# Attention steps: TensorE's preparation pieces between the two score pairs

### Which function is being tuned?

```python
x: (4, 512, 128); 16 heads of 8; E = 8 experts, top 2
mod = (silu(c) @ wmod) -> sa, ca, ga, sb, cb, gb          # per batch row
h = layernorm(x) * (1 + ca) + sa
# attention of h
q, k = l2_normalize(layernorm(h) @ w_q), l2_normalize(layernorm(h) @ w_k);  v = h @ w_v
resonance  = 0.5 + 0.5 * tanh((q @ k.T - 0.27) * 15)
modulation = resonance * gate_q * gate_k                  # gates: 0.25 + 0.75 * sigmoid(q @ g)
x = x + ga * ((modulation @ v) @ w_o + b_o)
h = layernorm(x) * (1 + cb) + sb
# experts: logits = h @ Ws + bs, the best 2 of 8, softmax weights
x = x + gb * sum_of_2(weight * ((silu(h @ Wg[e]) * (h @ Wu[e])) @ Wd[e]))
```

### Which lines change?

Score pairs are issued by separate calls, and the pieces of a step, with its filler matmul, stand between them; the values follow the second pair. The transposes of q and k become two pieces in two steps, and those of `hn` stand behind the values of step 0. The steps at which pieces stand move, the filler matmuls in the steps go from 42 to 22, and the 8 of the sums (`HEAT_SUMS`) and one ahead of the first scores are gone. ScalarE takes its copies of pieces between the two tanh, but for the last operand; VectorE and GpSimd work in an order that follows.

```diff
-    GATE_STEP, TURN_STEP, OPERAND_STEPS, SUMS_STEP = 8, 9, (12, 13, 14, 15), 5
+    H_STEP, QKV_STEPS, SUMS_STEPS = 0, (2, 3, 4, 5), (8, 6, 6, 6)
+    GATE_STEP, TURN_STEPS, OPERAND_STEPS = 8, (10, 11), (12, 13, 14, 15)
+    FIRST_STEPS = (1, 6, 9)
-    HEAT_SUMS = 2
-    PROJ_STEPS = (0, 2, 2, 1)
-    H2T_STEPS = (0, 6, 6, 3)
-    LOGIT_STEPS = (0, 8, 8, 5)
-    RANK_STEPS = (0, 14, 11, 7)
-    TURN_W_STEPS = (0, 13, 11, 8)
-    HEAT_STEPS = (5, 6, 7, 8, 9, 10, 11, 12, 14)
-    HEAT_LAST = (1, 2, 3, 4, 5, 6, 7, 8, 9, 10, 11, 12, 13, 14, 15)
+    PROJ_STEP = 1
+    H2T_STEPS = (0, 7, 7, 5)
+    LOGIT_STEPS = (0, 9, 9, 7)
+    RANK_STEPS = (0, 15, 13, 9)
+    TURN_W_STEPS = (0, 12, 12, 8)
+    HEAT_STEPS = ((6, 7, 9, 12, 14), (8, 12, 14), (8, 11, 14), (2, 3, 4, 6, 8, 10, 11, 12, 13, 14, 15))
-    FIRST_STEPS = (1, 4, 5)
...
@@ ScalarE
                         a.activation(tanh[:, n % 4], S[:, pr], ACT.Tanh, bias=-THRESHOLD * SHARPNESS,
                                      scale=SHARPNESS).then_inc(tanh_ready, 1)
-                    if b == 0 and s in FIRST_STEPS:
-                        operand(0, 1 + FIRST_STEPS.index(s))
+                        if pr == 0 and b == 0 and s in FIRST_STEPS:
+                            operand(0, 1 + FIRST_STEPS.index(s))
+                        if pr == 0 and more and s in TURN_STEPS:
+                            turned_qk(b + 1, TURN_STEPS.index(s))
+                        if pr == 0 and more and s in OPERAND_STEPS[:3]:
+                            operand(b + 1, OPERAND_STEPS.index(s))
+                    if more and s == OPERAND_STEPS[3]:
+                        operand(b + 1, 3)
...
@@ TensorE
             def prep_gate(b):
                 pe.wait_ge(gqe_ready, b + 1)
                 transposes(("gate", b), lambda tt: gqe[:, tt])
                 r = claim("csum", b)
-                heat(r[:], HEAT_SUMS)
...
-            def scores(b, s):
+            def scores(b, s, pr):
...
             for b in range(B):
-                more = b + 1 < B
                 for s in range(STEPS):
-                    scores(b, s)
+                    scores(b, s, 0)
+                    for name, *key in pieces(b, s):
+                        piece(name, *key)
+                    if s in HEAT_STEPS[b]:
+                        mm(AV[:], zeros[:], warm[:], start=False, stop=False)
+                    scores(b, s, 1)
                     if b == s == 0:
                         heat(AV[:], HEAT_START[3])
                     if s > 0:
                         values(b, s - 1)
-                        if s in (HEAT_STEPS if more else HEAT_LAST):
-                            mm(AV[:], zeros[:], warm[:], start=False, stop=False)
                     elif b > 0:
                         values(b - 1, STEPS - 1)
-                    if s == 0 and more:
-                        prep_x(b + 1)
...
-                    if more and s in OPERAND_STEPS:
-                        prep_operand(b + 1, OPERAND_STEPS.index(s))
+                    if s == H_STEP and b + 1 < B:
+                        prep_hn(b + 1)
```

More of the change, by code:

```diff
@@ L343, in adaln_block, with pieces @@
         operand_uses(0, 0)
+        def pieces(b, s):
+            more = b + 1 < B
+            if more and s == H_STEP:
+                yield "h", b + 1
+            if b >= 1 and s == PROJ_STEP:
+                yield "wo", b - 1
+            if more and s in QKV_STEPS:
+                yield "qkv", b + 1, QKV_STEPS.index(s)
+            if b == 0 and s in FIRST_STEPS:
+                yield "operand", b, 1 + FIRST_STEPS.index(s)
+            if s == SUMS_STEPS[b]:
+                yield "gate", b
+            if b >= 1 and s == H2T_STEPS[b]:
+                yield "h2T", b - 1
+            if b >= 1 and s == LOGIT_STEPS[b]:
+                yield "logit", b - 1
+            if more and s in TURN_STEPS:
+                yield "turn", b + 1, TURN_STEPS.index(s)
+            if b >= 1 and s == RANK_STEPS[b]:
+                yield "rank", b - 1
+            if more and s in OPERAND_STEPS:
+                yield "operand", b + 1, OPERAND_STEPS.index(s)
@@ L344, in adaln_block @@
         for b in range(B):
-            more = b + 1 < B
             for s in range(STEPS):
-                if s == 0 and more:
[L348 to L369, removed]
-                if more and s in OPERAND_STEPS:
-                    operand_uses(b + 1, OPERAND_STEPS.index(s))
@@ L372, in adaln_block @@
+                for name, *key in pieces(b, s):
+                    if name == "operand":
+                        operand_uses(*key)
+                    elif name == "turn":
+                        use(("qT", "kT")[key[1]], key[0])
+                    else:
+                        use(name, *key)
+                    if name == "gate":
+                        use("csum", b)
+                    if name == "h":
+                        use("hn", b + 1)
         use("wo", B - 1)
@@ L576, in _ @@
             unit_qk(1)
-            norm(2, 0)
             pool.wait_ge(mod_ready, 1)
@@ L583, in _ @@
             gated(1)
+            norm(2, 0)
             norm(2, 1)
@@ L587, in _ @@
             weights(3)
-            weights(4)
             norm2(0)
             squares(2, 0)
+            weights(4)
             squares(2, 1)
+            weights(5)
             second_rows(0)
-            weights(5)
             unit_qk(2)
-            norm(3, 0)
             weights(6)
             gated(2)
+            norm(3, 0)
             norm(3, 1)
+            residual(1)
             weights(7)
-            residual(1)
             store_rows(0, (0,))
-            weights(8)
             norm2(1)
             squares(3, 0)
+            weights(8)
             squares(3, 1)
+            weights(9)
             second_rows(1)
-            weights(9)
             unit_qk(3)
@@ L667, in full, with turned_qk @@
                 return R[:, ring_bank(*key)]
[L669 to L678, removed]
+            def turned_qk(b, a):
+                r = full(("qT", "kT")[a], b)
+                if b >= 1:
+                    act.wait_ge(ring_full, USE[("k", b - 1, QUADS - 1)] + 1)
+                if b == 0:
+                    act.wait_ge(spread_ready, 1)
+                nc.scalar.activation(qkT_hi[:, a], r[:], ACT.Copy).then_inc(hi_ready, 1)
             def operand(b, i):
@@ L709, in _ @@
             gates(0)
-            turned_qk(0)
+            turned_qk(0, 0)
+            turned_qk(0, 1)
             operand(0, 0)
@@ L1128, in _ @@
             prep_xnT(1)
+            prep_operands(0, 1)
             prep_qkv(1, 0)
-            prep_operands(0, 1)
             mod_gates(0, fT[:].rearrange("p (b d) -> p b d", d=D), h2T[:])
@@ L1138, in _ @@
             prep_qkv(1, 3)
+            weights(1)
             prep_operands(0, 2)
-            weights(1)
+            prep_rn(1)
+            prep_dots(1)
             prep_gqt(0)
             prep_operands(0, 3)
-            prep_rn(1)
-            prep_dots(1)
-            norms_center(2)
             weights(2)
@@ L1148, in _ @@
             prep_lo(1)
+            norms_center(2)
+            prep_operands(1, 0)
             norms_h(2)
             norms_h_stats(2)
-            prep_operands(1, 0)
-            norms_hn(2)
             for i in range(QUADS - 1):
                 value_operand(1, i)
+            prep_operands(1, 1)
             value_sums(1)
-            prep_operands(1, 1)
+            norms_hn(2)
+            prep_operands(1, 2)
             weights(3)
-            for i in range(2, QUADS):
-                prep_operands(1, i)
+            prep_operands(1, 3)
             for b in range(1, B - 1):
@@ L1166, in _ @@
                 value_operand(b, QUADS - 1)
+                post_x1(b - 1)
                 prep_qkv(b + 1, 0)
+                post_center(b - 1)
+                prep_qkv(b + 1, 1)
+                post_norm(b - 1)
+                prep_qkv(b + 1, 2)
                 weights(n)
[L1169 to L1173, removed]
                 prep_qkv(b + 1, 3)
                 weights(n + 1)
-                prep_gqt(b)
                 prep_rn(b + 1)
                 prep_dots(b + 1)
+                prep_gqt(b)
                 post_h2(b - 1)
-                if b + 2 < B:
-                    norms_center(b + 2)
                 weights(n + 2)
@@ L1184, in _ @@
                 post_logit(b - 1)
+                choose(b - 1)
                 prep_lo(b + 1)
-                choose(b - 1)
+                if b + 2 < B:
+                    norms_center(b + 2)
+                prep_operands(b + 1, 0)
                 if b + 2 < B:
@@ L1189, in _ @@
                     norms_h_stats(b + 2)
-                else:
+                for i in range(QUADS - 1):
+                    value_operand(b + 1, i)
+                if b + 2 == B:
                     ranks(b - 1)
+                prep_operands(b + 1, 1)
+                if b + 2 == B:
                     addresses(b - 1)
```

(75 more changed lines are left out.)

### Where does the old version spend its time?

The page is one execution under the profiler, slowest core; times in us unless marked ns, Lnnn a source line. Parts: engine busy times, 40 slices in busy tenths (PEclk is TensorE's granted clock), DMA queues, the critical chain, the costliest instruction groups (busy, mean ns, idle before and its releaser), DMA issues.

```text
span 302.4 us, 6181 instructions
## 1 busy us (share of the span) xinstructions
PE 263.9 (87%) x1788; PEld 161.8 (54%) x1803; DVE 199.1 (66%) x666; ACT 187.7 (62%) x309; POOL 137.3 (45%) x179
## 2 busy tenths in 40 slices
PE   2789799999999999999998999889999999999600
PEld 1364444334544344544333422378899999999500
DVE  7879766975589896886836355197764545545246
ACT  2262587999678998688995689633444554554200
POOL 6210923581154436349774117523677554454500
PEclk9999999999999999999999999999999999999955
DMA  5300063011101001001111001122233332200083
GB/s 120 108 1 0 2 165 96 0 48 50 41 7 47 24 6 57 25 23 34 37 54 57 24 7 50 46 65 72 73 108 94 93 84 66 60 30 37 35 285 140
DMA packets 19928, 17.93 MB, mean 59 GB/s; under 512 B 4233, under 2 KB 16585, under 8 KB 19897
## 3 DMA queue, kind: packets, MB, share of 16 engines
q1 hardware_dynamic: 15656, 11.75, 14.1%
q0 software_dynamic: 2272, 4.72, 4.4%
q10 hardware_dynamic: 1968, 1.07, 1.2%
HBM read 10.75 MB, written 6.78 MB: 58 GB/s over the span
## 4 chain that ended last, share of the span: by engine, by line
PE 62%; DVE 19%; ACT 7%; issue 7%; DMA 2%; POOL 0%; POOLq 0%; DVEq 0%; ACTq 0%
PE AV L1366 13%; PE S L1353 8%; PE R L1504 7%; ACT tanh L721 5%; PE AV L1491 3%; PE R L1336 3%; PE S L1472 3%; PE R L1315 3%; PE R L1301 3%; PE S L1477 2%; PE S L1473 2%; PE S L1474 2%; PE S L1476 2%; PE S L1475 2%; PE R L1491 2%
## 5 line engine op out<-in xcount | busy, mean ns | idle before, releaser
L721 ACT ACTIVATE tanh<-S 128x1024 f32<-128x1024 f32 x128 | 123.4, 1027 | 24.5 <-PE S L1353 23.9
L1366 PE MATMUL AV<-tanh,gvz 128*32 128x512 f32 x512 | 68.4, 605 | 0.3 <-issue 0.3
L1353 PE MATMUL S<-QA,KA 32*128 32x512 f32 x256 | 51.7, 489 | 4.2 <-ACT tanh L721 3.0
L632 POOL DMA_INDIRECT yrows<-proj,qkT x39 | 37.5, 960 | 34.8 <-DVE proj L1273 31.6
L748 ACT ACTIVATE sg<-S 128x344 f32<-128x344 f32 x39 | 17.9, 458 | 42.4 <-PE S L1477 42.4
L1264 DVE SCALAR_TENSOR_TENSOR hid<-sg,qkT,S 128x344 f32<-128x344 f32 x39 | 22.3, 572 | 30.0 <-ACT sg L748 29.7
L558 POOL DMA_INDIRECT xrows<-h2x,addr x32 | 31.3, 980 | 23.0 <-DVE h2x L1028 13.8
L1504 PE MATMUL R<-wd,hidT 128*128 (+1 forms) x234 | 32.6, 275 | 0.0
L1353 PEld LDWEIGHTS S<-QA,KA 32*128 32x128 f32 x256 | 21.6, 181 | 18.3 <-ACT tanh L721 11.8
L485 POOL TENSOR_TENSOR rstd<-ve,mhalf 128x4 f32<-128x4 f32 x12 | 12.5, 1045 | 41.2 <-DVE ve L820 41.1
L1504 PEld LDWEIGHTS R<-wd,hidT 128*128 128x128 f32 (+1 forms) x234 | 29.2, 191 | 0.2 <-issue 0.2
(11 more groups left out here) (200 smaller groups left out, 541.7 us busy)
## 6 DMA issues: line engine op xcount, KB each, us to landing
qkT<-xrows SPq DMA_DIRECT2D x39, 66.0 KB, 1.9
wraw<-in_L_ffn_Wg SPq DMA_DIRECT2D x8, 172.0 KB, 2.4
wraw<-in_L_ffn_Wu SPq DMA_DIRECT2D x8, 172.0 KB, 2.2
xin<-in_L_attn_x SPq DMA_DIRECT2D x4, 256.0 KB, 3.2
wd<-in_L_ffn_Wd SPq DMA_DIRECT2D x8, 128.0 KB
room<-yrows SPq DMA_DIRECT2D x4, 256.0 KB, 4.4
gvz<-yrows ACTq DMA_DIRECT2D x4, 256.0 KB, 5.1
out_x<-xin SPq DMA_DIRECT2D x4, 256.0 KB, 2.0
```

The costliest lines, as they stand in the source:

```text
L632: pool.indirect_dma_start(yrows, bass.IndirectOffsetOnAxis(ap=xg.bitcast(I32)[:, j % XRING, D:D + 1], axis=0), yv[:, j % YRING], None).the ...
L721: a.activation(tanh[:, n % 4], S[:, pr], ACT.Tanh, bias=-THRESHOLD * SHARPNESS, scale=SHARPNESS).then_inc(tanh_ready, 1)
L1353: last = mm(S[:, pr, u], KA[r0:r0 + 32, i, kt * P:(kt + 1) * P], QA[r0:r0 + 32, i, :], start=True, stop=True)
L1366: last = mm(AV[32 * lane:32 * lane + 32, :], gvz[:, kt, i, lane], tanh[:, n % 4, lane % 2], start=s == 0, stop=s == STEPS - 1)
```

### What were the times without the change?

| | us |
|---|---|
| time, median of 3 runs (lowest, highest) | 306.15 (304.66, 309.72) |
| the profiled execution: its own time | 304.49 |
| the profiled execution: its span | 302.4 |
| busy: TensorE / VectorE / ScalarE / GpSimd | 263.9 / 199.1 / 187.7 / 137.3 |

### What was expected?

The prediction took TensorE, with ScalarE close behind, to bound the attention rounds. Filled stalls -6, fewer fillers -6 and new breaks +9 summed to about -3 us, giving 303.0 us, range 295 to 310.

### Faster or slower?

Change in run time: +2.8%.

The kernel after takes 314.39 us (median of 4 runs, 313.49 to 315.11); the kernel before, timed beside it, 306.36 us. The ratio is 1.0279, with an interval of 1.0238 to 1.032: slower by 8.0 us. Ratios and their intervals are formed without the executions that ran over 1.5% longer than the quickest of their kernel; medians take in all. The profiled execution of the kernel after took 313.49 us, with a span of 311.8 us. Busy are TensorE 276.5 us (before 263.9), VectorE 198.0, ScalarE 192.3 and GpSimd 136.7 us. By the profile TensorE is busy for longer, although the steps have 20 filler matmuls fewer.

The account below looks back on a forecast made before the run.

Parts of the forecast that it names:

- the worst case: Whole kernel: every break costs the full 0.44 us and no stall goes, pieces waiting for transposed data; about 313 us.
- The term for the breaks: Attention steps with a piece: score pairs no longer run at once, +0.33 us each, 25 to 30 new breaks, +8 to +10 us.
- The term for filled stalls: Attention rounds: new order fills waits for tanh, 1 to 1.5 us a round, 2 us more in the last, together -6.
- The term for the fillers: Attention steps and sums pieces: about 20 filler matmuls and 8 removed, some 0.23 us each, near 6 us saved.

### Why was the prediction wrong?

The forecast was a little faster, 303.0 us with a range to 310; it came out 2.8% slower. What bounds the attention rounds was read rightly: TensorE, with ScalarE waiting for it. The way in which the change could lose was named too, the score pairs no longer running at once, with about 313 us as the worst case. The sum set a cost of 8 to 10 us for that against gains of 6 us from stalls that the new order fills and 6 us from the missing fillers. It failed on the gains, and on what it left out.

**Main cause: the break between the score pairs.** The four score matmuls of a step run at the same time: four show 0.51 us from start to end and two show 0.50 us. With a piece between the pairs a projection step goes from 2.33 to 2.76 us, one pair's 0.43 us. With the two pairs put back together, and nothing else changed, the kernel took 308.76 us in place of 314.39, so 5.6 of the 8.0 us are this. Of this, 4.4 us came off the last three of the four rounds, where the clock is full in both profiles. The Trainium skill says in "TensorEngine Tiling (Array Packing)", section "Key Properties", that different tiles can execute in parallel and that a change of tiling mode drains the engine. The trace agrees with the first by the 0.51 and 0.50 us; the second would fit the 0.43 us from a pair to a 128-row matmul, against 0.23 us from one 32-row matmul to the next (37.27 to 37.50 us in the kernel after), but no run here isolates it.

**The term for the breaks, +8 to +10 us,** had the count right: 25 to 30 were forecast, and 61 steps of 64 have their pairs apart in place of 33. It was too large, not too small: undoing the breaks was worth 5.6 us. Part of what a break undone gives turns into a wait for tanh: between 75 and 206 us the weight loads of the scores wait 35.0 us for it with the pairs together, and 13.9 us with them apart.

**The term for filled stalls, -6 us, failed.** It took 11.8 us in which the weight loads of the scores waited for tanh as time that pieces would fill, 1 to 1.5 us a round and 2 us more in the last. That wait did not shrink: between 60 and 206 us it is 15.8 us in the kernel after and 11.0 before, and ScalarE's wait for scores 21.7 us and 20.6. Nor was it idle time of TensorE. In the second and the third round the kernel before had TensorE busy 39.57 of 40.55 and 39.62 of 40.67 us, only 1.0 us idle in each; in the last it was 34.39 of 38.34. With the pairs together the second and third round took 81.6 us, and 81.25 before, with 16 fillers fewer, so nothing of the gain shows there. The last round did gain: 38.34 to 36.73 us, and 35.68 with the pairs together. It has 6 fillers fewer, some 1.4 us by the price below, so at most about 1.2 us of the 2 came.

**The term for the fillers, -6 us, came in by half.** It priced TensorE's time for a filler rightly, 0.23 us each: with 28 put back into the kernel after, the last three rounds, at full clock in both profiles, took 5.0 us more for the 21 among them, 0.24 us each. It left out the clock. The whole kernel took 317.34 us, only 3.0 us more, at a mean clock of 0.961 to 0.974 and not 0.950 to 0.964. That the fillers cause the higher clock is likely, but rests on four executions of each kernel. What a filler cost in its old place, behind the values, no run here isolates.

**The opening was missing from the sum.** The prediction held that projections, ranks and stores come at about the same time. In the first round's second step the first values ran, before, while TensorE waited for VectorE; after, the piece that waits for VectorE stands ahead of them, and they start at 39.51 us and not at 34.18. With the first two steps put back in the old order the kernel took 309.40 us, 5.0 us less. By the two profiles 1.7 us of this is a dip of the granted clock ahead of anything changed, and of the 2.8 us in the changed stretch up to 1.8 us is a second dip fewer, so the order itself is at least 1.0 us. Whether the change makes dips likelier stays open: ahead of the first one, TensorE runs the same instructions in both.

Taken singly, the break (5.6 us) and the opening with its dips (5.0 us), less what the missing fillers gained (3.0 us), come to 7.6 of the 8.0 us. That leaves 0.4 us of loss to the filled stalls, where -6 us stood. The sum is rough, since the clock is in two of its terms. With the pairs together and the old opening it took 304.51 us, 2.4 us below the kernel before beside it (306.95 us); the missing fillers alone would cover that.

### What carries over to other kernels?

Before putting work between two groups of matmuls, ask whether they share the array now: if four show the duration of two, the gap costs a whole group wherever TensorE is the bound. Waits of weight loads aren't a reserve by themselves: take a stall as recoverable only where TensorE itself stands idle, here 1.0 us in each of two rounds beside 11.8 us of such waits in all. Price fillers both ways, by their 0.24 us of TensorE and by the mean clock of several executions with and without them. And a piece that moves ahead of ready work must itself be ready, above all in the first steps, where its producers are late.

### What did the runs show of the hardware?

The granted clock fell from 2.4 to 1.2 GHz for long stretches of a kernel whose TensorE was never idle for long. In the kernel with the pieces behind the values, TensorE was busy 8.08 of the 10.80 us ahead of the fall at 69.8 us, with waits of 1.2 us and below between matmuls; the clock then stood at half for 23.9 us; such a stretch comes three times in the kernel, and its mean clock was 0.857. In the first 45 us the dips are short (3.4 us in the kernel after), and the first of them comes and goes with the same instructions of TensorE. This is TensorE in the kernel after and in the one with the opening put back, on the same projection of batch 0:

```profile
15.84 1.11 PE L1325 MATMUL R<-wproj,room 128*128 128x288 f32 x2 [1.07 <-DVE room L878]
16.74 0.63 PE L1326 MATMUL R<-wproj,room 128*128 128x128 f32 x2
```

```profile
15.84 0.72 PE L1325 MATMUL R<-wproj,room 128*128 128x288 f32 x2 [1.07 <-DVE room L878]
16.40 0.38 PE L1326 MATMUL R<-wproj,room 128*128 128x128 f32 x2
```

Both start at 15.84 us; 0.90 us to the next matmul kind in one, 0.56 in the other. Dips of the clock make part of the spread of the kernel before, 303.7 to 310.0 us over its 13 runs in the last comparison, where the mean clock was 0.975 in the fastest and 0.958 in the slowest.
